# The first attention: two orders changed, and an addition moved from VectorE to ScalarE and GpSimd

### Which function is being tuned?

```python
def _L0_attn_a_ref(x, w_qkv, w_fproj, b_fproj, w_out, b_out):
    qkv = x @ w_qkv.T
    q, k, v = jnp.split(qkv, 3, axis=-1)
    ...
    q = q * cos + rotate_half(q) * sin + fenc
    k = k * cos + rotate_half(k) * sin + fenc
    dots = jnp.einsum('bhid,bhjd->bhij', q, k) * scale
    attn = jax.nn.softmax(dots, axis=-1)
    out = jnp.einsum('bhij,bhjd->bhid', attn, v)
    out = out.transpose(0, 2, 1, 3).reshape(b, n, INNER)
    return out @ w_out.T + b_out
x = x + _L0_attn_a_ref(_layernorm(x, axis=-1), ...)
```

### What was edited?

PE's order for a unit was: shift of the other rows, scores of the unit after next, shift of the own rows, 24 products. It becomes: shift of the own rows, products, scores, shift of the other rows; the exponential is now released by the other rows. The output product of a step was added to x by VectorE straight from `side`. Now ScalarE copies it to SBUF (`out_sum`) between the exponential and the rounding of the fourth unit, GpSimd adds the copy to x one step later, and PE may write `side` again once the copy is made.

```diff
             def query(g):
...
                 else:
-                    pe.wait_ge(x_added, n - 6)
+                    pe.wait_ge(sum_copied, n - 6)
                 project(g, Q, proj_ready["q"])
...
             def shift(g, u, own):
                 n = 4 * g.number + u
                 if own:
-                    pe.wait_ge(shift_begun, n + 1)
-                else:
...
                     pe.wait_ge(max_ready, n + 1)
                     if not (g.first() and u < 2):
                         pe.wait_ge(pt_split, n - 1)
+                else:
+                    pe.wait_ge(products_ready, n + 1)
...
                     done = pe.matmul(turned[:, u % 2, h, :, rows], neg_max[rows, u, h:h + 1].to_broadcast([half, P]),
-                                     unit[rows, rows].unsqueeze(1).to_broadcast([half, TPB, half]), start=not own,
-                                     stop=False, skip_group_check=True)
+                                     unit[rows, rows].unsqueeze(1).to_broadcast([half, TPB, half]), start=own,
+                                     stop=not own, skip_group_check=True)
                 if not own:
-                    done.then_inc(shift_begun, 1)
-
-            def turned_score(g, u):
+                    done.then_inc(turned_ready, 1)
+
+            def turned_products(g, u):
...
-                done.then_inc(turned_ready, 1)
+                done.then_inc(products_ready, 1)
...
             def by_heads(g, u):
                 if g.there():
-                    shift(g, u, False)
+                    shift(g, u, True)
+                    turned_products(g, u)
                 to = g if u < 2 else g.ahead(1)
                 if to.there():
                     score(to, (u + 2) % 4)
                 if g.there():
-                    shift(g, u, True)
-                    turned_score(g, u)
+                    shift(g, u, False)
...
+            def copy_sum(g):
+                tiles = output_tiles(g)
+                columns = slice(tiles[0] * P, (tiles[-1] + 1) * P)
+                act.wait_ge(sum_ready, g.sums() + 1)
+                at_least(act, x_added, g.sums())
+                act.activation(out_sum[:, columns], side[:, columns], ACT.Copy).then_inc(sum_copied, 1)
...
                 if g.there():
                     exps(g, 3)
+                if not g.first(4):
+                    copy_sum(g)
+                if g.there():
                     probs_hi(g, 3)
...
+            def add_out(g):
+                tiles = output_tiles(g)
+                columns = slice(tiles[0] * P, (tiles[-1] + 1) * P)
+                of = g.ahead(-4).batch * TPB
+                x = x_all[:, of + tiles[0]:of + tiles[-1] + 1, :].rearrange("p t c -> p (t c)")
+                pool.wait_ge(sum_copied, g.sums() + 1)
+                pool.tensor_tensor(x, out_sum[:, columns], x, ALU.add).then_inc(x_added, 1)
...
                     if nxt.there():
                         rotated_lo(nxt, which)
+                if not last.first(4):
+                    add_out(last)
...
-            def add_out(g):
-                dve.wait_ge(prep.bias_added, BLOCKS)
-                dve.wait_ge(sum_ready, g.sums() + 1)
-                tiles = output_tiles(g)
-                of = g.ahead(-4).batch * TPB
-                x = x_all[:, of + tiles[0]:of + tiles[-1] + 1, :].rearrange("p t c -> p (t c)")
-                dve.tensor_tensor(x, side[:, tiles[0] * P:(tiles[-1] + 1) * P], x, ALU.add).then_inc(x_added, 1)
...
-                if not g.first(4):
-                    add_out(g)
```

More of the change, by code:

```diff
@@ L438, in first_attention @@
         ot = s.sb("ot", [P, A_PAIRS, SEQ], F32)
+        out_sum = s.sb("out_sum", [P, SEQ], F32)
         scores = s.ps("scores", [P, HQ, SEQ])
@@ L460, in first_attention @@
         max_ready = s.sem("max_ready")
-        shift_begun = s.sem("shift_begun")
+        products_ready = s.sem("products_ready")
         turned_ready = s.sem("turned_ready")
@@ L470, in first_attention @@
         sum_ready = s.sem("sum_ready")
+        sum_copied = s.sem("sum_copied")
         x_added = s.sem("x_added")
@@ L574, in project_v @@
                 else:
-                    pe.wait_ge(x_added, g.ahead(-2).sums() + 1)
+                    pe.wait_ge(sum_copied, g.ahead(-2).sums() + 1)
                 a = g.residue
@@ L612, in turned_score @@
                 q = slice(u * P, (u + 1) * P)
-                for i, (of_k, of_q) in enumerate(((rot_hi, rot_hi), (rot_hi, rot_lo), (rot_lo, rot_hi))):
+                for of_k, of_q in ((rot_hi, rot_hi), (rot_hi, rot_lo), (rot_lo, rot_hi)):
                     for j in range(TPB):
@@ L617, in turned_score @@
                             done = pe.matmul(turned[:, u % 2, h, j, :], of_k[rows, par, 1, j * P:(j + 1) * P],
-                                             of_q[rows, par, 0, q], start=False, stop=(i == 2 and j == TPB - 1),
-                                             skip_group_check=True)
-                done.then_inc(turned_ready, 1)
+                                             of_q[rows, par, 0, q], start=False, stop=False, skip_group_check=True)
+                done.then_inc(products_ready, 1)
             def score(g, u):
@@ L670, in turn_out @@
                 else:
-                    pe.wait_ge(x_added, g.sums() + 1)
+                    pe.wait_ge(sum_copied, g.sums() + 1)
                 for t in range(TPB):
@@ L868, in value_lo @@
                                    ALU.subtract).then_inc(v_split, 1)
+            def add_out(g):
[5 more added lines that the diff above has]
+                pool.tensor_tensor(x, out_sum[:, columns], x, ALU.add).then_inc(x_added, 1)
             def step(g):
-                nxt, later = g.ahead(1), g.ahead(2)
+                last, nxt, later = g.ahead(-1), g.ahead(1), g.ahead(2)
                 for which in range(2):
@@ L879, in step @@
                     value_lo(nxt)
+                if g.at(STEPS):
+                    add_out(g)
             prep.pool_rstd(pool, 0)
```

### Where does the old version spend its time?

The page is one execution under the profiler, slowest core; times in us unless marked ns, Lnnn a source line. Parts: engine busy times, 40 slices in busy tenths (PEclk is TensorE's granted clock), DMA queues, the critical chain, the costliest instruction groups (busy, mean ns, idle before and its releaser), DMA issues. The chain is left out here.

```text
span 1213.6 us, 46999 instructions
## 1 busy us (share of the span) xinstructions
PE 1077.0 (89%) x19757; PEld 804.0 (66%) x19757; DVE 1031.2 (85%) x1690; ACT 932.7 (77%) x1283; POOL 799.6 (66%) x699
## 2 busy tenths in 40 slices
PE   1379999999999999999999999999967889989788
PEld 0256777777777777777777777777745756666567
DVE  5589999999999999999999999999858588888673
ACT  2579999989989899899898998989824466666454
POOL 3758988888888888888888888888324112212131
PEclk9889999999999999999999999999979899999989
DMA  6011211112112111111111211211000011111001
GB/s 234 18 36 41 49 39 46 46 38 52 40 41 52 37 48 44 39 49 42 46 46 38 50 42 40 53 37 46 12 3 4 24 37 46 30 32 49 4 18 53
DMA packets 38712, 51.63 MB, mean 43 GB/s; under 512 B 12326, under 2 KB 19656, under 8 KB 38248
## 3 DMA queue, kind: packets, MB, share of 16 engines
q1 hardware_dynamic: 35528, 44.70, 14.1%
q10 hardware_dynamic: 2976, 3.94, 1.0%
HBM read 6.64 MB, written 2.10 MB: 7 GB/s over the span
## 5 line engine op out<-in xcount | busy, mean ns | idle before, releaser
L927 DVE TENSOR_TENSOR ah_pt_lo<-ah_turned,ah_pt_hi 128x1024 f16<-128x1024 f32 x256 | 312.2, 1220 | 37.6 <-ACT ah_pt_hi L745 37.5
L920 DVE TENSOR_REDUCE ah_neg_max<-ah_scores 128x2 bf16<-128x1024 f32 x256 | 310.9, 1214 | 0.0
L738 ACT ACTIVATE ah_turned<-ah_turned 128x1024 f32<-128x1024 f32 x256 | 261.1, 1020 | 25.4 <-PE ah_turned L617 25.4
L745 ACT ACTIVATE ah_pt_hi<-ah_turned 128x1024 f16<-128x1024 f32 x256 | 262.2, 1024 | 8.2
L659 PE MATMUL ah_pv<-ah_v_hi,ah_pt_hi 128*128 128x65 f16 x2048 | 213.9, 195 | 1.2 <-DVE ah_heads_out L935 1.0
L660 PE MATMUL ah_pv<-ah_v_lo,ah_pt_hi 128*128 128x64 f16 x2048 | 212.0, 192 | 0.0
L661 PE MATMUL ah_pv<-ah_v_hi,ah_pt_lo 128*128 128x65 f16 x2048 | 210.9, 193 | 0.0
L659 PEld LDWEIGHTS ah_pv<-ah_v_hi,ah_pt_hi 128*128 128x128 f16 x2048 | 184.7, 97 | 21.7 <-issue 1.3
L528 POOL TENSOR_TENSOR ah_sin_part<-ah_sin_part,aw_sin 128x512 f32<-128x512 f32 x126 | 160.0, 1270 | 54.7 <-DMA ah_sin_part<-ah_qk_full 54.2
L660 PEld LDWEIGHTS ah_pv<-ah_v_lo,ah_pt_hi 128*128 128x128 f16 x2048 | 187.6, 98 | 0.7
L661 PEld LDWEIGHTS ah_pv<-ah_v_hi,ah_pt_lo 128*128 128x128 f16 x2048 | 187.7, 97 | 0.0
(11 more groups left out here) (251 smaller groups left out, 2487.3 us busy)
## 6 DMA issues: line engine op xcount, KB each, us to landing
ah_sin_part<-ah_qk_full SPq DMA_DIRECT2D x512, 64.0 KB, 2.1
b_k_stack<-b_k_hi SPq DMA_DIRECT2D x64, 32.0 KB, 1.9
out_x<-m_x_all SPq DMA_DIRECT2D x8, 256.0 KB, 2.0
m_x_all<-in_x ACTq DMA_DIRECT2D x1, 1792.0 KB, 9.0
b_q_stack<-b_q_hi ACTq DMA_DIRECT2D x56, 32.0 KB, 2.0
p_w_raw<-in_w_a SPq DMA_DIRECT2D x1, 1344.0 KB, 11.2
b_k_stack<-b_k_lo SPq DMA_DIRECT2D x32, 32.0 KB, 2.1
b_q_stack<-b_q_lo SPq DMA_DIRECT2D x32, 32.0 KB, 2.0
```

The source lines that it names most:

```text
L738: act.activation(turned[:, u % 2, :, :, :], turned[:, u % 2, :, :, :], ACT.Exp).then_inc(exp_ready, 1)
L745: act.activation(pt_hi[:, u, :, :, :], turned[:, u % 2, :, :, :], ACT.Copy).then_inc(pt_hi_ready, 1)
L920: dve.tensor_reduce(neg_max[:, u, :], scores[:], AX.X, ALU.max, negate=True).then_inc(max_ready, 1)
L927: dve.tensor_tensor(pt_lo[:, u, :, :, :], turned[:, u % 2, :, :, :], pt_hi[:, u, :, :, :], ALU.subtract).then_inc(pt_split, 1)
```

### How long did it take before?

| | before |
|---|---|
| time, median of 3 (lowest to highest) | 1213.72 us (1213.7 to 1215.79) |
| the profiled execution: its time, its span | 1215.4 us, 1213.6 us |
| busy over the span, PE, DVE, ACT, POOL | 1077.0, 1031.2, 932.7, 799.6 us |
| busy from 200 to 750 us, PE, DVE, ACT, POOL | 531.38, 509.96, 495.23, 472.21 us |
| granted TensorE clock from 200 to 750 us | 1.00 |

### What did the forecast say?

No engine is full; they wait in a ring, and with every engine's floor near 11.6 to 11.7 us the step falls from 12.73 to 11.9 us. 0.83 us x 62 steps = 51 us gives 1162 us, range 1142 to 1196 us.

### Faster or slower?

Change in run time: -4.0%.

The changed kernel takes 1166.2 us (median of 4, 1163.18 to 1168.42) where the kernel before takes 1213.71 us. The ratio is 0.9604, with a 95% interval of 0.9579 to 0.9628. The profiled execution took 1163.18 us, its span is 1161.3 us.

A forecast was written before the change was run, and what follows sets the result against it.

The forecast's parts named there:

- The products leave the ring: First attention's loop: 24 products done before the scores shorten score matmul to exponential, 1.36 us, by about 0.7 us.
- Freeing the query projection from VectorE's addition: First attention's step: projection follows ScalarE's copy instead, removing a large part of ScalarE's 0.78 us wait.
- Removing the addition: First attention's step: VectorE no longer adds the output to x, which frees it of 0.28 us a step.
- a term of the sum: The 0.28 us subtracted in VectorE's forecast minimum step time, 12.73 - 0.86 - 0.28 = 11.6 us.
- The copy costs ScalarE 0.27 us: Added 128-column copy on ScalarE, where the exponential's completion is waited for anyway: some 0.27 us, about 0.1 us net.
- GpSimd's addition: Added in each step: some 0.35 us; GpSimd, busy 10.93 us, then needs about 11.6 us with gaps.
- Floors near 11.6 us: Least step times: VectorE 11.6 us, ScalarE about 11.7, GpSimd about 11.6; some waiting stays, so 11.9 us.
- The way to the other side: Fourth unit's probabilities wait for the output sum, rotated keys come late: 0.1 us a step more, 1220 us; slower 0.05.

### Why was the prediction right, and where its reasons were not?

The main cause: the change shortens two chains of waits that stood in different places of the step and held VectorE up one after the other. (A step is the work for one pair of heads.) The order on PE takes 24 products out of the way from a maximum to the next exponential; alone it brought 1213.7 us to 1188.0 us, with the wait for the rounded probabilities gone (23.8 us to nothing in a stretch of 550 us). The copy of the output sum on ScalarE within the fourth unit, with the addition on GpSimd, hands the shared PSUM bank `side` to the next query projection early; alone it brought 1200.2 us, with VectorE's wait for the query projection gone (13.2 us). Both together gave 1166.2 us, a step of 11.89 instead of 12.73 us, and the rest of the program kept its 284 us.

- *The products leave the ring, which gets about 0.7 us shorter, more than the waits that hang on it.* Right in the mechanism: VectorE's wait for the rounded probabilities went from 23.8 to 0.2 us and ScalarE's for the exponential's input from 15.8 us to nothing. The size holds for the third unit, 1.21 us from its score matmul to its exponential and now 0.56 us. In the fourth, from which 0.7 us was forecast, only 0.45 us went (1.36 to 0.91 us), since ScalarE gets to that exponential late.
- *Freeing the query projection from VectorE's addition takes a large part of ScalarE's 0.78 us wait before it copies the query.* Right: 33.5 us of waiting in 550 us became 15.9 us, or 0.34 us a step. How tight this is I had not seen. With the copy of the sum placed one instruction later on ScalarE, the kernel took 1221.0 us, slower than before the change.
- *Removing the addition frees VectorE of 0.28 us a step.* This step failed as a term of the sum. With the copy on ScalarE kept and the addition put back on VectorE, at another place in its order, the steps in which the addition took 0.28 us still lasted 11.89 us. So in the kernel after, VectorE's relief of 0.28 us is worth nothing; the early release of the bank is what pays. That kernel took 1187.3 us all the same, because 25 of its 60 one-tile additions were held up by GpSimd for 0.7 us each. GpSimd is the better place for the addition for that reason, which was not in the prediction.
- *The copy costs ScalarE 0.27 us, about 0.1 net.* Right: 0.28 us long; it starts in the gap between the exponential and the rounding that reads it, and the rounding begins 1.11 us after the exponential instead of 1.06 us, so 0.05 us net.
- *GpSimd's addition takes some 0.35 us and fills its round to 11.6 us.* It takes 0.46 us, and GpSimd is busy 521.9 of 550 us, 11.28 us a step. It does not matter: with the addition cut to 2 columns the kernel took 1166.4 us.
- *Floors near 11.6 us and some waiting, so 11.9 us a step.* The number was met (11.89 us), the reason was not, so that it came out so near is luck in part. VectorE was indeed busy 11.63 us a step, but its work does not set the step: in the kernel with the addition put back on it, it carried 0.28 us more at the same 11.89 us wherever GpSimd did not hold it up. The step is one ring without slack, over ScalarE (7.91 us of back-to-back work from the query's copy to the copy of the transposed heads, and 0.64 us of that copy), PE's output product, values and query projection (2.57 us) and VectorE's product with the cosine (0.77 us). With the copy of the transposed heads 0.52 us later and no work added to any engine, the step grew by 0.52 us to 12.41 us and the kernel to 1196.3 us. Had the work of VectorE or GpSimd set the step, the place of that copy should have cost little.
- *The way to the other side: ScalarE stalls on the output sum, or GpSimd delays the rotated keys.* Neither came. ScalarE shows no wait for the sum, and GpSimd has 13 us of waiting left in 550 us.

The forecast was 1162 us, 4 us below the measured median. The spans of the two profiled executions differ by 52.3 us, as the steps do, and the four executions of after spread over 5 us. Why they spread is open, since only one has a trace.

### What carries over to other kernels?

When no engine is full, look for the ring: take two equal instructions one step apart and walk from one to the other over what each waits for, until the pieces add up to the step. Only what shortens such a piece pays, and where two ways of equal length lie side by side, both have to get shorter. An instruction of 0.28 us at the wrong place in an engine's order cost 0.96 us a step here. Where several producers share one PSUM bank, try a copy out of it on the engine that can make it earliest, with the arithmetic on the copy later and elsewhere. Before an addition of two SBUF tensors goes to VectorE beside a busy GpSimd, look at whether the two overlap.

### What did the runs show of the hardware?

- A VectorE addition of 128x128 float32 with both inputs in SBUF took 0.28 us when GpSimd paused and 1.0 to 1.25 us when it began in the first 0.5 us of a GpSimd instruction of 1.27 us that reads SBUF; it ended some 0.14 us after that instruction did. Where it met only the last 0.1 to 0.6 us of one, it took 0.28 to 0.70 us. Whether the two collided changed in the course of one execution, in long stretches, so the same kernel ran at two paces, 11.89 and 12.62 us a step.
- A GpSimd addition of 128 columns of float32 took 0.46 us and one of 512 columns 1.27 us, so by a straight line through the two about 0.19 us are fixed (an estimate).
- In the kernel after, PE waits 0.18 us for the last product before the other rows' shift, although the score matmul lies between them (25.3 us in 139 waits). The semaphore there is needed for the bank: the Trainium skill, "PSUM — Partial Sum Buffer", section "PSUM bank collisions raise a hardware error", says that different row tiles must not access one PSUM bank at the same time and that software has to keep them apart. No run here shows what happens without it.
